# The heads of a chunk's inner product interleaved with the down products of the sequence before

## The edit

For the chunks 1 to 3 of every round with a feed forward part, `intra` and the `down` of the chunk before are replaced by one function. It takes up the waits of both at its head, and then issues for each head two down products (the high parts of `rT` in the first four heads, the low parts in the last four) and the head's own product. The two sums go to different banks. The semaphore of the down product is raised behind the last of its products, that of the heads behind the last head. `down` at its old place is gone; the fourth one at the end of the round stays.

```diff
--- before.py
+++ after.py
@@ -1428,6 +1428,28 @@
                            Xdt[:, c % 2, h * HD:(h + 1) * HD], start=True, stop=True)
                 i.then_inc(intra_mm, 1)
 
+            def intra_down(s, c):
+                pe.wait_ge(m_done, at(s, 2 * NC, 2 * c + 1))
+                pe.wait_ge(xdt_done, at(s, 2 * NC, 2 * c))
+                pe.wait_ge(y_done, at(s, NC, c - 1))
+                d = c - 1
+                if d == 0:
+                    pe.wait_ge(r_done, at(s - 1, NJ, NJ - 1))
+                    pe.wait_ge(rh_done, at(s - 1, NJ, NJ - 1))
+                    pe.wait_ge(rl_done, at(s - 1, NLP, NLP - 1))
+                    pe.wait_ge(rlv_done, at(s - 1, NJ - NLP, NJ - NLP - 1))
+                elif d >= 2:
+                    pe.wait_ge(ot_done, at(s - 1, NC, 2 * d - 4))
+                for h in range(NH):
+                    for j in (2 * h, 2 * h + 1):
+                        i = mm(down_banks[d][:, 0:DM], rT[:, j // NJ, j % NJ, d * P:(d + 1) * P], w_dn[:, j % NJ, :],
+                               start=(j == 0), stop=(j == 2 * NJ - 1))
+                    if h == NH - 1:
+                        i.then_inc(dn_mm, 1)
+                    i = mm(ps_y[:, h * HD:(h + 1) * HD], Mb[:, 2 * (c % 2) + h // 4, h % 4, :],
+                           Xdt[:, c % 2, h * HD:(h + 1) * HD], start=True, stop=True)
+                i.then_inc(intra_mm, 1)
+
             def inter(s, c):
                 pe.wait_ge(h_done, at(s, NC - 1, c - 1))
                 mm(ps_i[:, :], xc[:, XC, c * P:(c + 1) * P], hst[:, (c - 1) % 2], start=True, stop=True).then_inc(inter_mm, 1)
@@ -1537,7 +1559,10 @@
                         inter(s, c)
                     if c < NC - 1:
                         decay_logs(s, q, c + 1, 0)
-                    intra(s, c)
+                    if c and ffn:
+                        intra_down(s, c)
+                    else:
+                        intra(s, c)
                     if c == 2 and nxt:
                         pe.wait_ge(x2_done, at(s, NC, 0))
                         dt_product(s + 1)
@@ -1577,8 +1602,6 @@
                         if c == 3 and nxt:
                             project(s + 1, 0)
                             project(s + 1, 1)
-                        if ffn:
-                            down(s - 1, c - 1)
                         if c == 3 and nxt:
                             pe.wait_ge(yT_copied, at(s, NC, 2))
                             cumulate(s + 1)
```

## The program it belongs to

```python
xn = layernorm(x)
z, xBC, dt = split(xn @ in_proj_w.T)
x_, B, C = split(silu(causal_conv4(xBC)))           # 512, 128, 128 channels
dt = softplus(dt + dt_bias)                          # 8 heads
h_t = h_(t-1) * exp(dt*A) + x_t * dt * B_t           # 8 heads of 64, state 128
y = rmsnorm(h_t @ C_t + D * x_) * norm_w * silu(z)
x = x + y @ out_proj_w.T
xn2 = layernorm(x)
r = relu(xn2 @ up.T)                                 # 1024 hidden, low rank part folded into up
out = x + (r * r) @ down.T
```

## Where the time went without the edit

| what | value |
|---|---|
| time, median of 3 | 1253.69 us (1252.99 to 1255.13) |
| span of the profiled execution | 1249.7 us |
| mean granted TensorE clock | 0.966 |
| PE matmuls busy | 1067.6 us, 85% |
| PE weight loads busy | 697.5 us, 56% |
| DVE busy | 1032.5 us, 83% |
| ACT busy | 716.1 us, 57% |
| POOL busy | 679.4 us, 54% |

### Profiler output for the unedited kernel

One profiled execution on the slowest core, in us unless ns is written; L12 is line 12 of the kernel. 1 busy time (PEld: TensorE's weight loads), 2 busy tenths in 40 slices (PEclk: granted clock), 3 DMA queues, 4 the chain that ended last, 5 costly groups with the idle time before them and its releaser, 6 DMA issues.

```text
span 1249.7 us, 23106 instructions
## 1 busy us (share of the span) xinstructions
PE 1067.6 (85%) x7541; PEld 697.5 (56%) x7541; DVE 1032.5 (83%) x1988; ACT 716.1 (57%) x1265; POOL 679.4 (54%) x894
## 2 busy tenths in 40 slices
PE   4677989889998889898898898998898888989877
PEld 3355565555656556564655556564565646556553
DVE  7788788878889789887888788887888978889753
ACT  3753657547474655746565474756657465755633
POOL 6552374745547374653747456473755546474563
PEclk9897999999999999999999999999999999999998
DMA  5000000000000001000000000000010000000000
GB/s 164 1 2 1 18 5 31 1 25 13 10 26 6 32 1 35 1 10 27 5 31 1 19 18 10 26 6 31 1 35 1 9 28 5 31 1 18 1 18 18
DMA packets 24696, 22.40 MB, mean 18 GB/s; under 512 B 5352, under 2 KB 24064, under 8 KB 24576
## 3 DMA queue, kind: packets, MB, share of 16 engines
q1 hardware_dynamic: 24576, 20.84, 5.2%
HBM read 12.45 MB, written 8.39 MB: 17 GB/s over the span
## 4 chain that ended last, share of the span: by engine, by line
issue 31%; POOL 24%; DVE 21%; ACT 12%; PE 10%; DVEq 1%; POOLq 1%; DMA 1%; ACTq 0%; SPq 0%
POOL rT L425 5%; DVE acc L973 3%; POOL ti L397 2%; DVE r L1048 2%; ACT xc L581 2%; POOL x2l L421 2%; POOL tok L384 2%; POOL hd L390 2%; POOL rv L403 2%; PE ps_t L1328 2%; PE ps_f L1489 2%; POOL rv L415 2%; POOL ygl L409 1%; POOL xl L378 1%; DVE xn L891 1%
## 5 line engine op out<-in xcount | busy, mean ns | idle before, releaser
L425 POOL TENSOR_TENSOR rT<-r,rT 128x512 f16<-128x512 f32 x96 | 130.7, 1363 | 171.5 <-ACT rT L636 171.4
L1048 DVE TENSOR_TENSOR r<-r 128x512 f32<-128x512 f32 x128 | 123.1, 964 | 72.1 <-ACT r L632 67.0
L983 DVE TENSOR_TENSOR Mb<-Lb,Gm 128x512 f32<-128x512 f32 x128 | 133.9, 1056 | 23.3 <-ACT Lb L605 23.3
L1427 PEld LDWEIGHTS ps_y<-tok,Mb 128*128 128x128 f32 x1024 | 125.1, 194 | 36.1 <-DVE Mb L983 23.1
L1427 PE MATMUL ps_y<-tok,Mb 128*128 128x64 f32 x1024 | 124.9, 276 | 15.2 <-DVE Mb L983 15.2
L636 ACT ACTIVATE rT<-r 128x512 f16<-128x512 f32 x128 | 80.8, 631 | 86.0 <-DVE r L1048 85.9
L409 POOL TENSOR_TENSOR ygl<-yg,ygh 128x512 f16<-128x512 f32 x64 | 80.5, 1258 | 87.3 <-ACT ygh L617 87.3
L1328 PE MATMUL ps_f<-xn2T,w_up 128*128 128x512 f16 x474 | 116.8, 383 | 3.0 <-ACT r L632 1.8
L1328 PE MATMUL ps_t<-w_o,ygT 128*128 128x256 f16 x768 | 97.8, 279 | 23.2 <-DVE tok L997 17.5
L621 ACT ACTIVATE x2h<-xn 128x256 f16<-128x256 f32 x64 | 26.6, 415 | 135.0 <-DVE xn L1041 135.0
L1328 PEld LDWEIGHTS ps_t<-w_o,ygT 128*128 128x128 f16 x768 | 74.3, 102 | 45.6 <-DVE tok L997 25.4
(11 more groups left out here) (274 smaller groups left out, 2832.6 us busy)
## 6 DMA issues: line engine op xcount, KB each, us to landing
x_sb<-in_L_attn_u SPq DMA_DIRECT2D x16, 512.0 KB, 3.5
out<-ob SPq DMA_DIRECT2D x64, 128.0 KB, 1.7
tok<-in_L_attn_in_proj_w SPq DMA_DIRECT2D x1, 1280.0 KB
rT<-in_L_ffn_w_fc SPq DMA_DIRECT2D x1, 1024.0 KB, 8.1
rT<-in_L_ffn_w_proj SPq DMA_DIRECT2D x1, 1024.0 KB, 10.6
Lb<-in_L_attn_out_proj_w SPq DMA_DIRECT2D x1, 512.0 KB, 5.7
raw_u<-in_L_ffn_u SPq DMA_DIRECT2D x1, 64.0 KB, 10.4
tok<-in_L_attn_in_proj_w SPq DMA_DIRECT2D x1, 8.0 KB
```

Of the source, the lines that this page charges most:

```text
L425: nc.gpsimd.tensor_tensor(rT[:, LO, j], r2[:, j % 2], rT[:, HI, j], ALU.subtract).then_inc(rl_done, 1)
L983: V.tensor_tensor(Mb[:, 2 * (c % 2) + g], Lb[:, g].rearrange("p (h t) -> p h t", h=4), Gm[:, c].unsqueeze(1).to_broadcast([P, 4, P]), ALU. ...
L1048: V.tensor_tensor(r2[:, j % 2], r[:, j % 2], r[:, j % 2], ALU.mult).then_inc(r2_done, 1)
L1427: i = mm(ps_y[:, h * HD:(h + 1) * HD], Mb[:, 2 * (c % 2) + h // 4, h % 4, :], Xdt[:, c % 2, h * HD:(h + 1) * HD], start=True, stop=True)
```

## On the chip

New time over old: 1.0865, so slower.

The changed kernel takes 1361.70 us (median of 4, 1360.22 to 1363.08) against 1253.34 us of the kernel before on the same chip. The ratio is 1.0865, with an interval of 1.0849 to 1.088: 108.4 us slower, or 7.2 us in each of the fifteen rounds with a feed forward part. That lies outside the range of the prediction, whose direction was right.

What follows compares the result with a forecast made beforehand. PE, DVE, ACT and POOL were taken to work in a ring of waits, PE busy but not setting the pace alone. Terms 3.9 + 1.1 - 0.4 = 4.6 us a round, times fifteen 69 us, gave 1322 us, range 1292 to 1346.

Steps and rivals of the forecast that it cites:

- That the wait would reach the end of the round: Chunk 1: heads wait 5.9 us for rT, delaying what stands behind on PE; DVE's x_tokens about 4 us later.
- The sum of 4.6 us a round, 69 us: Whole round: 3.9 + 1.1 - 0.4 = 4.6 us lost, times fifteen rounds 69 us.
- the upper part of the range: Room, up to 1346 us, for a PE that idles longer being granted a lower clock for a while; not summed.
- What hides behind the down products: Interleaved groups: part of the heads' loads hides, 3.5 to about 3.0 us, 0.45 us a group, at most 20 us.
- Chunk 2 costs 1.1 us a round: Chunk 2: group about 1.3 us longer than the heads alone; dt_product moves by as much, delaying DVE's L922.
- Chunk 3 has slack: Chunk 3: no cost counted, as its y_sum comes 3 us after the heads.
- Some 0.4 us come back where DVE idled 1.11 us for POOL: DVE: some 0.4 us a round regained from its 1.11 us idle stretch waiting for POOL.
- The strongest way to the other side: Slack in the ring absorbs the wait for rT, PE's saving counts in full: 1234 us; faster by over 0.2%: 4%.

## Looking back

### Why the forecast of slower was right and its size was wrong

The main cause of the 108.4 us is the new wait in chunk 1, with the lower clock that it brings: 69.0 us, the later chunks included, are left when the clock is kept full through the wait, and 39.5 us are the clock. The heads' product there, which was ready to run, was tied to a down product whose input `rT` DVE delivers some 6 us later. PE stood idle for 5.75 us in each of fifteen rounds, 86.5 us in all. With only that wait moved ahead of the heads, and nothing interleaved, the kernel took 1355.0 us; with chunk 1 put back as it was and the other two chunks interleaved it took 1257.8, against 1253.2 us of the kernel before.

- **That the wait would reach the end of the round: right.** The forecast saw that the down product of chunk 1 was late in its old place for a reason, and that decay logs, gate transpose, state product and transpose of x stand behind the heads on PE. DVE waited 5.10 us for the heads, and its `x_tokens` (L992) came 6.42 us later than before, where the forecast had about 4.
- **The sum of 4.6 us a round, 69 us: right at the full clock, and only there.** The failed step is the one that left the clock out of the sum, to the upper part of the range, which had 24 us of room for it; it cost 39.5. PE's granted clock fell to 0.50 in the wait, so the group behind it took 5.44 us in one round, 5.67 on average, instead of the 3.10 it takes in chunk 2. With the wait filled by 25 matmuls that nobody reads the clock stayed at 1.00, the group took 3.12 us and the kernel 1322.2 us (1315.4 to 1323.8). That is 39.5 us below the changed kernel: the missing term. That it is also the forecast's 1322 to the microsecond is in part luck: at the full clock chunk 1 cost 4.0 us a round (3.9 forecast), chunk 2 0.6 (1.1 forecast) and chunk 3 0.2 (nothing forecast), and 0.3 came back (0.4 forecast), so errors of half a microsecond cancelled. The trace of the kernel before had the rates at both levels: in one round the state product (L1441) took 1.08 us, and in the next, behind an idle stretch of about the same length, 2.02 us (rows below). So the price of the lower level could be read there, and the wait that was forecast was three times as long as the idle stretch after which it had been granted once.
- **What hides behind the down products: right and small.** A group of eight heads and sixteen down products takes 3.10 us in one stream, against 1.73 us for the heads and, by estimate from their 1.91 us with some 0.16 us of overlap taken off, 1.75 for the down products before; 0.38 us saved, 0.45 forecast. In chunks 2 and 3 it brought nothing, as PE then waited longer for other engines: in one round the wait for DVE ahead of the output product behind chunk 2 grew from 0.75 to 1.38 us. In chunk 1, once the wait was there, it helped: with chunk 1 alone interleaved the kernel took 1337.5 us, with the same wait and nothing interleaved 1355.0.
- **Chunk 2 costs 1.1 us a round: too high by about half.** DVE did wait for the dt product, 1.6 us. But two operations of DVE that had overlapped with POOL (0.99 and 1.21 us in one round) took 0.19 and 0.69 us when they came later, so `y_sum` of chunk 2 came only 0.6 us later on average. With chunks 2 and 3 interleaved alone the kernel lost 4.6 us in all; its rounds took 0.7 us more each, and about 5 us came back ahead of the first and behind the last, for a reason that was not measured.
- **Chunk 3 has slack: nearly right.** Its `y_sum` came 0.2 us later behind that of chunk 2 than before (10.59 against 10.36 us); it was not run alone.
- **Some 0.4 us come back where DVE idled 1.11 us for POOL: about right in size, not in place.** That idle stretch stayed (1.02 us in the changed kernel). Between `x_tokens` and it DVE took 0.3 us less.

Timeline of PE in the kernel before, chunk 1 of two rounds, for the state product at both levels of the clock:

```profile
606.29 0.40 PE L1449 MATMUL ps_t<-ident,ygh 128*128 128x128 f16 x4 [1.70 <-ACT xnT L558]
...
606.74 1.08 PE L1441 MATMUL ps_i<-tok,Bt 128*128 128x512 f32 x2
...
677.27 0.61 PE L1449 MATMUL ps_t<-ident,ygh 128*128 128x128 f16 x4 [1.74 <-ACT xnT L558]
...
678.10 2.02 PE L1441 MATMUL ps_i<-tok,Bt 128*128 128x512 f32 x2
```

The strongest way to the other side, a saving of 20 us with the wait absorbed, did not come. The two halves of the change do not add up: chunk 1 alone cost 84.3 us, chunks 2 and 3 alone 4.6, and all three 108.4, 19.5 us more. With chunk 1 alone the clock came back earlier in the group, which took 5.10 us on average instead of 5.67; that explains 8.6 us. The rest lies almost wholly ahead of the first and behind the last group of chunk 1, and its cause is open.

### What to carry to other kernels

Here fusing two streams of PE, which works in a fixed order, gave both the later of their two start times. Before asking what overlap it saves (0.38 us here), look up when each stream's last input is ready, and what stands behind the one that could have started. An idle stretch on PE is to be priced twice, by its length and by the matmuls behind it at half the clock, where a trace shows the clock falling in such stretches. An interleaving that needs no new wait, as in chunks 2 and 3, cost 4.6 us by itself here and gained nothing, as PE's time was not what those chunks waited for. An interleaving that ends later also holds back what stands behind it: the dt product came late for DVE.

### What the runs showed of the hardware

- More work on PE made the kernel faster. With 25 useless matmuls of 0.22 us in a wait of 5.75 us, the granted clock stayed at 1.00 through the group behind it, and 39.5 us of 108.4 came back.
- The same wait was followed by different stretches at the lower clock. In one round each it was most of the 5.44 us group in the changed kernel, over 7 us where the heads stood alone behind it, and some 3.2 us where only chunk 1 was interleaved. There the same 32 matmuls took 4.62 us in one round and 5.95 us in another, both behind 5.8 us of wait. A fixed charge for each wait would be wrong.
- DVE's multiplication into `Mb` (L983), both inputs in SBUF, took 0.68 us where POOL was idle and 1.21 us in a place where POOL worked. The Trainium skill, "SBUF — State Buffer", section "Who interferes with whom", says that a DVE instruction with two SBUF inputs contends with a GpSimd instruction that reads SBUF. The trace agrees for this one. Either engine can be the one that is slowed: with chunk 1 alone interleaved L983 took 0.68 us in one round beside an operation of POOL (L421) that took 1.22 us, and where L983 was the slower one, with 1.21 us, L421 took 0.67. It means that a later start on DVE can be given back in part: on average the wait for the dt product grew by 1.5 us, and 0.9 us came back.
- Eight f32 heads of 64 columns take 1.73 us alone, 0.216 us each, with weight loads recorded at 192 ns. Between f16 products of 256 columns a head adds (3.10 - 1.75) / 8 = 0.17 us by estimate, only some 0.05 us less, so little of a load hides.
